# Two-layer routed transformer block: scores in groups of four and one projection bank in the second attention

## The diff under test

Scores go to four banks, and at every even step TensorE issues the scores of two steps, four heads, ahead of the transposes of P. One bank instead of two serves context transposes, keys and values; keys' second half waits for the evacuation of the first, and two tiles of values share the bank. x^T and q lie in the unused part of P^T's second bank: x is transposed in step 0 and queries are projected in step 2, both ahead of P's transposes, and ScalarE evacuates them right behind P^T. The matmuls with `turn` are gone: VectorE shuffles partitions, for keys after a GpSimd product with sin, for queries before the VectorE product with sin. The sign is now in the sin tables.

```diff
-        SCORE_BANK = tuple(k % 3 for k in range(15)) + (1,)
+        BANKS = 4
-        front = [pb(f"front{i}", [P, 512]) for i in range(2)]
+        front = pb("front", [P, 512])
-        q_ps = front[0][:, 0:DC * S]
-        q_turn_ps = front[0][:, DC * S:2 * DC * S]
+        q_ps = pt_ps[:, 1, NC1 * S:(NC1 + DC) * S]
+        xT_ps = q_ps.rearrange("p (j s) -> p j s", j=DC)
 # GpSimd
+                def k_sin(b, m):
+                    pool.wait_ge(Kb_ready, DC * b + m + 1)
+                    nc.gpsimd.tensor_tensor(out=Ks[:, m, :], in0=Kb[:, m, :], in1=sin, op=ALU.mult).then_inc(Ks_ready, 1)
                         q_cos(f)
+                        k_sin(f, 0)
                         k_cos(f, 0)
                         q_add(f, other)
+                        k_sin(f, 1)
+                        k_add(f, other, 0)
                     if is_within(g):
                         x_rstd(g)
                     if is_within(f):
-                        k_add(f, other, 0)
                         k_cos(f, 1)
 # ScalarE
                         pT_evacuate(b, s)
+                        if is_within(b + 1):
+                            beside_pT(b + 1, s)        # s == 0: x^T; s == 2: q
                         exp_of_step(b, turn_of, s + 1, 1)
 # TensorE
-                def turn_queries(b): ...
-                def turn_keys(b, m): ...
                 def front_step(b, s):
+                    if s in (0, 1):
+                        c_transposes(b, s)
+                    if s in (2, 3):
+                        keys(b, s - 2)
+                    if s == 4:
+                        values(b, 0)
+                        values(b, 1)
                     if s == 6:
                         values(b, 2)
+                def beside_transposes(b, s):
+                    if s == 0:
+                        x_transposes(b)
+                    if s == 1:
+                        pe.wait_ge(xT_ready, b + 1)
+                    if s == 2:
+                        queries(b)
+                    if s == 3:
+                        pe.wait_ge(Qb_ready, DC * (b + 1))
                     for k in (2 * s, 2 * s + 1):
-                        wait(pe, masked, H1 * b + bank_before(k) + 1)
+                        wait(pe, masked, H1 * b + k - BANKS + 1)
                 def transposes(b, s):
                     wait(pe, PT_ready, STEPS * b + s)
+                    if is_within(b + 1):
+                        beside_transposes(b + 1, s)
                 def body(b, turn_of):
                     for s in range(STEPS):
-                        score_of_step(b, turn_of, s + 2)
+                        if s % 2 == 0:
+                            score_of_step(b, turn_of, s + 2)
+                            score_of_step(b, turn_of, s + 3)
                         transposes(b, s)
 # VectorE
                 def q_turn(b, turn_of):
-                    dve.wait_ge(q_turned, b + 1)
+                    wait_apart(dve, Qb_ready, DC * (b + 1), dve_tally)
+                    v.stream_shuffle(Qs[:, :, :], Qb[:, :, :], turn)
+                    v.drain()
                 def k_turn(b, turn_of, m):
-                    v.tensor_tensor(KT[:, turn_of, m, :], front[1 - m][:, 0:SC], sin, ALU.mult).then_inc(k_turn_read, 1)
+                    wait_apart(dve, Ks_ready, DC * b + m + 1, dve_tally)
+                    v.stream_shuffle(KT[:, turn_of, m, :], Ks[:, m, :], turn).then_inc(k_turn_read, 1)
-                    if s in (6, 7):
-                        v_evacuate(b, turn_of, s - 6)      # and tile 2 in step 0 of the next batch
+                    if s == 5:
+                        v_evacuate(b, turn_of, 0)
+                        v_evacuate(b, turn_of, 1)
+                    if s == 7:
+                        v_evacuate(b, turn_of, 2)
```

More of the change, by code:

```diff
@@ L1750, in attention_1 @@
     X, mask_all = res["X"], res["mask_all"]
-    ident, turn = con["ident"], con["turn"]
+    ident = con["ident"]
+    turn = [c + HD1 // 2 if c % HD1 < HD1 // 2 else c - HD1 // 2 for c in range(32)]
     cos, sin, causal = con["cos"], con["sin"], con["causal"]
@@ L1779, in head_of @@
             return 8 * m + 2 * j + o
[L1781 to L1785, removed]
         def three_terms(high, low, right_high, right_low):
@@ L1810, in attention_1 @@
         Kc = sb("Kc", [P, DC, SC])
+        Ks = sb("Ks", [P, DC, SC])
         KT = sb("KT", [P, 2, DC, SC])
@@ L1813, in attention_1 @@
         Qc = sb("Qc", [P, 2, DC, S])
+        Qs = sb("Qs", [P, DC, S])
         QT = sb("QT", [P, 2, 2, DC, S])
@@ L1831, in attention_1 @@
         tT = sb("tT", [P, DC, S])
-        scores_ps = [pb(f"scores{i}", [P, 512]) for i in range(3)]
+        scores_ps = [pb(f"scores{i}", [P, 512]) for i in range(BANKS)]
         pt_ps = pb("pt", [P, 2, 512])
-        front = [pb(f"front{i}", [P, 512]) for i in range(2)]
+        front = pb("front", [P, 512])
         tail_ps = pb("tail", [P, 512])
@@ L1841, in attention_1 @@
         logits_ps = tail_ps[:S, 480:480 + E]
-        xT_ps = front[0][:, 0:DC * S].rearrange("p (j s) -> p j s", j=DC)
-        q_ps = front[0][:, 0:DC * S]
-        q_turn_ps = front[0][:, DC * S:2 * DC * S]
+        q_ps = pt_ps[:, 1, NC1 * S:(NC1 + DC) * S]
+        xT_ps = q_ps.rearrange("p (j s) -> p j s", j=DC)
         pool_tally = res["pool_tally"]
@@ L1867, in attention_1 @@
         v_done = sem("v_done")
-        k_turned = sem("k_turned")
-        q_turned = sem("q_turned")
+        Ks_ready = sem("Ks_ready")
         Kb_ready = sem("Kb_ready")
@@ L2022, in _ @@
                 pool.wait_ge(weights_in, 16 * N_WEIGHTS)
[L2023 to L2026, removed]
+                gather(0)
+                x_rstd(0)
+                add_bo(0)
+                gather(1)
+                k_sin(0, 0)
+                k_sin(0, 1)
+                x_rstd(1)
+                add_bo(1)
                 q_cos(0)
@@ L2047, in cT_evacuate @@
                     act.wait_ge(cT_done, DC * b + c + 1)
-                    nc.scalar.activation(ctxT_h[:, c, 0:SC], front[1][:, 0:SC], ACT.Copy).then_inc(c_high, 1)
+                    nc.scalar.activation(ctxT_h[:, c, 0:SC], front[:, 0:SC], ACT.Copy).then_inc(c_high, 1)
                 def q_evacuate(b):
@@ L2060, in k_evacuate, with beside_pT @@
                     act.wait_ge(k_done, DC * b + m + 1)
-                    nc.scalar.activation(Kb[:, m, :], front[1 - m][:, 0:SC], ACT.Identity, bias=bk[:, m:m + 1], scale=1.0).then_inc(Kb_ready, 1)
+                    nc.scalar.activation(Kb[:, m, :], front[:, 0:SC], ACT.Identity, bias=bk[:, m:m + 1], scale=1.0).then_inc(Kb_ready, 1)
                 def front_step(b, s):
[L2064 to L2069, removed]
+                    if s in (1, 2):
+                        cT_evacuate(b, s - 1)
                     if s in (3, 4):
                         k_evacuate(b, s - 3)
+                def beside_pT(b, s):
+                    if s == 0:
+                        xT_evacuate(b)
+                    if s == 2:
+                        q_evacuate(b)
                 def rT_evacuate(b):
@@ L2125, in _ @@
                     front_step(0, s)
+                    beside_pT(0, s)
                 exp(0, 0, 0)
@@ L2137, in x_transposes @@
                     pe.wait_ge(q_in_ready, b + 1)
-                    wait(pe, V_ready, NC1 * (b - 1) + 2)
+                    wait(pe, Qb_ready, DC * b)
                     for c in range(DC):
@@ L2150, in c_transposes @@
                     for t, (k0, n) in enumerate(CTX_TILES):
-                        last = nc.tensor.transpose(front[1][:, k0:k0 + n], ctx_in[:n, t, c * P:(c + 1) * P], ident[:n, :n])
+                        last = nc.tensor.transpose(front[:, k0:k0 + n], ctx_in[:n, t, c * P:(c + 1) * P], ident[:n, :n])
                     last.then_inc(cT_done, 1)
@@ L2159, in queries @@
                     last.then_inc(q_done, 1)
-                def turn_queries(b):
-                    pe.wait_ge(Qb_ready, DC * (b + 1))
-                    mm(q_turn_ps, turn, Qb[:, :, :].rearrange("p m s -> p (m s)"), start=True, stop=True).then_inc(q_turned, 1)
                 def keys(b, m):
@@ L2167, in keys @@
                     if m == 1:
-                        pe.wait_ge(q_turn_read, b + 1)
+                        pe.wait_ge(Kb_ready, DC * b + 1)
                     ms = slice(m * P, (m + 1) * P)
@@ L2172, in keys @@
                     for n, (w, x) in enumerate(terms):
-                        last = mm(front[1 - m][:, 0:SC1], w, x, start=(n == 0), stop=(n == len(terms) - 1))
+                        last = mm(front[:, 0:SC1], w, x, start=(n == 0), stop=(n == len(terms) - 1))
                     last.then_inc(k_done, 1)
-                def turn_keys(b, m):
-                    pe.wait_ge(Kb_ready, DC * b + m + 1)
-                    mm(front[1 - m][:, 0:SC], turn, Kb[:, m, :], start=True, stop=True).then_inc(k_turned, 1)
                 def values(b, j):
[L2181 to L2184, removed]
+                    if j == 0:
```

(46 more changed lines are left out.)

## The computation

```python
x = x + xattn_0(...); x = x + ffn_0(...)
# second attention
q = rope(reshape(layernorm(x) @ wq.T + bq)); k = rope(reshape(ctx @ wk.T + bk))
v = reshape(ctx @ wv.T + bv)
#   rope(x) = x * cos + concat(-x2, x1) * sin     x1, x2: the halves of a head's 16 channels
scores = einsum('bhqd,bhkd->bhqk', q, k) / sqrt(16) + causal + padding
x = x + einsum('bhqk,bkhd->bqhd', softmax(scores), v) @ wo.T + bo
x = x + ffn_1(...)            # top-2 routed experts
```

## The kernel as it stood

| | value |
|---|---|
| median of 3 runs | 2655.36 us (2654.96 to 2658.22) |
| the profiled execution | 2653.2 us, span 2651.4 us |
| TensorE busy | 2462.6 us, 93% |
| VectorE busy | 1634.6 us, 62% |
| ScalarE busy | 1321.2 us, 50% |
| GpSimd busy | 713.8 us, 27% |
| scores of attention 1 (L2257) | 1024 matmuls, 221.8 us busy |
| transposes of P (L2273) | 1536 matmuls, 230.1 us busy |

### Profiler output for the unedited kernel

How to read it: one execution, slowest core, us unless ns; L and a number is a source line. 1 busy time by engine, 2 the same in 40 slices (tenths; PEclk the granted TensorE clock), 3 DMA queues, 4 the chain that set the end, 5 groups by cost and what they waited for, 6 DMA issues and landing times. The chain is left out here.

```text
span 2651.4 us, 58913 instructions
## 1 busy us (share of the span) xinstructions
PE 2462.6 (93%) x19256; PEld 1916.8 (72%) x19256; DVE 1634.6 (62%) x4923; ACT 1321.2 (50%) x3330; POOL 713.8 (27%) x785
## 2 busy tenths in 40 slices
PE   5999999999999969969999999999972999999998
PEld 4777777777777759957777777777751788878887
DVE  4666666666666545536666666666746566666653
ACT  3555555555555535526777777777741233323331
POOL 0121121121121142023333333333310243334442
PEclk9999999999999969979999999999975999999999
DMA  5100100000000024410100010010010233323321
GB/s 151 64 16 20 46 16 20 14 17 19 14 21 14 6 79 136 139 32 26 32 24 29 29 31 24 28 31 29 24 63 5 75 78 73 76 77 80 80 31 18
DMA packets 115130, 118.25 MB, mean 45 GB/s; under 512 B 32660, under 2 KB 104188, under 8 KB 114940
## 3 DMA queue, kind: packets, MB, share of 16 engines
q1 hardware_dynamic: 76128, 93.87, 11.4%
q0 software_dynamic: 38912, 23.18, 4.7%
HBM read 90.58 MB, written 26.21 MB: 44 GB/s over the span
## 5 line engine op out<-in xcount | busy, mean ns | idle before, releaser
L2369 DVE CUSTOM_DVE_ANT_0 a_prob<-a_scores,a_mask 100x361 f32<-100x361 f32 x512 | 251.6, 528 | 92.3 <-PE a_scores L2257 74.0
L2093 ACT ACTIVATE a_prob<-a_prob,a_low 100x361 f32<-100x361 f32 x512 | 301.0, 589 | 10.4 <-DVE a_low L2369 10.4
L2273 PEld LDWEIGHTS a_pt<-ident,a_prob 100*121 100x121 f32 x1536 | 186.3, 187 | 139.3 <-issue 95.9
L2109 ACT ACTIVATE a_PT<-a_pt 121x600 f32<-121x600 f32 x256 | 172.0, 672 | 176.4 <-PE a_pt L2273 172.8
L1372 POOL DMA_INDIRECT out_x<-e_y,e_token_of x64 | 136.2, 2128 | 354.8 <-ACT e_y L1536 337.9
L2273 PE MATMUL a_pt<-ident,a_prob 100*121 100x100 f32 x1536 | 230.1, 286 | 1.4 <-ACT a_PT L2109 1.3
L2257 PE MATMUL a_scores<-a_KT,a_QT 32*100 32x361 f32 x1024 | 221.8, 511 | 5.5 <-POOL a_KT L1992 4.8
L423 ACT ACTIVATE a_prob<-a_prob,a_low 100x461 f32<-100x461 f32 x256 | 173.7, 679 | 95.0 <-DVE a_low L755 95.0
L1522 ACT ACTIVATE e_sg<-e_gate 128x500 f32<-128x500 f32 x128 | 75.4, 589 | 285.8 <-PE e_up L1453 268.7
L755 DVE CUSTOM_DVE_ANT_0 a_prob<-a_scores,a_mask 100x461 f32<-100x461 f32 x256 | 153.2, 637 | 103.6 <-PE a_scores L606 95.8
L1715 DVE TENSOR_TENSOR e_sg<-e_sg,e_up 128x500 f32<-128x500 f32 x128 | 86.3, 674 | 186.3 <-ACT e_sg L1522 185.9
(11 more groups left out here) (310 smaller groups left out, 6732.3 us busy)
## 6 DMA issues: line engine op xcount, KB each, us to landing
a_ctx_in<-in_ctx SPq DMA_DIRECT2D x64, 256.0 KB, 2.7
raw_up<-in_W SPq DMA_DIRECT2D x8, 1024.0 KB, 10.1
raw_down<-in_W SPq DMA_DIRECT2D x8, 1024.0 KB, 5.4
raw_up<-in_pre SPq DMA_DIRECT2D x8, 1024.0 KB, 5.0
raw_gate<-in_gate SPq DMA_DIRECT2D x8, 1024.0 KB, 8.1
raw_down<-in_post SPq DMA_DIRECT2D x8, 1024.0 KB, 12.2
a_ctx_in<-in_ctx SPq DMA_DIRECT2D x64, 105.0 KB, 2.4
disp<-zero SPq DMA_DIRECT2D x2, 2000.0 KB
```

The source lines that it names most:

```text
L2093: nc.scalar.activation(prob[:, k % 8, 0:SC], prob[:, k % 8, 0:SC], ACT.Exp, bias=low[:, k % 8:k % 8 + 1], scale=-1.0, accum_out=rsum[:, tu ...
L2109: nc.scalar.activation(PT[:, PT_SLOT[s], :, :], pt_ps[:KC1, :, 0:NC1 * S], ACT.Copy).then_inc(PT_ready, 1)
L2273: last = nc.tensor.transpose(pt_ps[:KC1, r, c * S:(c + 1) * S], prob[:, k % 8, c * KC1:(c + 1) * KC1], ident[:S, :S])
L2369: v.tensor_tensor_reduce(out=prob[:, k % 8, 0:SC], in0=scores_ps[SCORE_BANK[k]][:S, 0:SC], in1=mask[:, turn_of, :], scale=1.0, scalar=FLT_ ...
```

## Timing with the edit

Run time went down by 1.0%.

The kernel took 2629.89 us (2627.46 to 2631.58), against 2656.36 us before: a ratio of 0.990, 95% interval 0.989 to 0.992. The profiled execution took 2629.78 us, its span is 2628.0 us. It is 26.5 us faster, where 68 were forecast, and lies above the range.

What follows compares the result with a forecast made beforehand. TensorE was taken to set the time at 24.2 us a batch; savings less waits gave 22.3, 1.9 less, or 59 us over 31 intervals. The stated sum was 2655 - 68 = 2587 us, 2543 to 2628 in 8 of 10 cases.

Steps and rivals of the forecast that it cites:

- The turn matmuls save 1.7 us: On TensorE, dropping the query turn (0.43 us) and two key turns (0.65 us each counted) saves 1.7 us a batch.
- Four heads take 1.05 us, where two pairs take 1.56: TensorE's scores issued in fours: a second head costs only about 0.1 us; four such groups save 2.0 us a batch.
- Waits for the minima and the values' evacuations, 0.9 us: Scores of four wait for the last VectorE step's minima, behind query's shuffle or values' evacuations: about 0.9 us lost in all.
- The loop of P^T's evacuation, exponential and transposes gives back 0.5 us: P^T's one pair of banks makes a 1.90 us loop; odd steps fall to or below it, losing about 0.5 us.
- Queries and their evacuation cost 0.4 us: Queries now sit between scores and transposes, their evacuation ahead of an exponential: 0.4 us of the saving lost.
- VectorE's and GpSimd's added work fits their idle time: The work added on VectorE and GpSimd fits their idle time; no cost was given for it.
- TensorE's own work: TensorE's work falls from 24.2 to about 20.5 us a batch; 2541 us if the order costs nothing.

## Review

### Why the prediction was wrong: the banks were not free when the four scores came

The change made the kernel 26.5 us faster, 2656.4 to 2629.9. The prediction said 68, and 27 to 112 as its range. The main cause of the shortfall: scores issued four at a time need all four banks freed by VectorE's minima, which come last in VectorE's steps; that cost 2.3 us a batch of waiting where 0.9 were forecast. The second: the odd steps, left without scores, no longer cover two round trips through ScalarE and VectorE, some 1.6 us a batch, where the prediction had 0.9 for its loop and its queries together. With scores issued in pairs again and all else of the change kept, the kernel took 2616.2 us; with the shuffles as the only change to the kernel before, 2614.5. So the shuffles bring all of the gain and more, and the grouping takes 13.7 us back. The prediction's own terms came to 1.9 us a batch and 59 us, which is 2596; the other 9 of its 68 us had no term.

Point by point, per batch of the second attention (24.20 us before, 23.58 after):

- *The turn matmuls save 1.7 us.* Right in kind and nearly in size: shuffles alone brought 1.48 us a batch and 41.7 us in all. TensorE had no idle time before, so nearly all of what it sheds counts.
- *Four heads take 1.05 us, where two pairs take 1.56.* Too cautious, by luck on the side that hides the next error: it forecast 2.0 us a batch, and 6.2 to 3.2 are 3.0. Where the banks are free, four heads took 0.80 us, and two 0.78. A head's matmuls use 32 rows, where the key turns used 128. The Trainium skill, TensorEngine Tiling (Array Packing), Theoretical Speedup, gives the bound: a dimension of at most 32 allows a speedup of up to four. The trace agrees: twice the heads took 0.02 us more.
- *Waits for the minima and the values' evacuations, 0.9 us.* This is the step that failed. The score groups of steps 4, 6 and 0 took 1.91, 1.41 and 1.33 to 1.46 us and not 0.80: 2.3 us of waiting. So the groups with their waits saved 0.7 us a batch against the kernel before, and not 2.0 less 0.9. The minima of step 3 stood behind VectorE's wait of 1.30 us for the evacuated query, its turn and the mixing of x. Two runs show that VectorE is what they wait for. With VectorE's minima ahead of its other work in steps 3, 5 and 7, the groups of steps 4 and 6 took 0.79 and 0.91, a batch 22.64 us, and the kernel 2613.8; half of the 1.7 us of waits returned as a wait for the router's input, which VectorE then wrote later. With exponentials and minima both leaving out 181 of 361 columns it took 2593.7, while exponentials alone cut so left it at 2628.1. The Trainium skill, TensorEngine Tiling (Array Packing), PSUM Bottleneck, puts the general case: tiling speeds up TensorE but not the evacuation of PSUM, which may become the bottleneck. The trace agrees: TensorE's four scores in 0.80 us meet four minima of 527 ns, one after another.
- *The loop of P^T's evacuation, exponential and transposes gives back 0.5 us.* Not borne out as the loop: with exponentials 152 ns shorter each, a batch still took 23.58 us. What odd steps lost is largely something else that the prediction never named. The second half of the context's transposes waits for VectorE to have read the first from the only projection bank, and no scores stand between: 1.60 us from P's transposes to it, 0.72 with pairs, so 0.88 us a batch. With the output projection moved into that gap, on top of the minima first, a batch fell by another 0.41 us.
- *Queries and their evacuation cost 0.4 us.* Right in kind, too small: in step 3 P's transposes started 0.3 us late behind the query's evacuation and took 0.4 us longer, since an exponential stood behind it too. With pairs neither showed. These 0.7 us are read from the traces and no run isolated them. The rest of the new layout of banks, with pairs, took 23.01 us a batch against 22.72 for the shuffles alone: 0.29 us.
- *VectorE's and GpSimd's added work fits their idle time.* It fits in sum and not in place. With the shuffles alone TensorE stayed busy throughout. In the changed kernel VectorE was busy 73% of the time, but its work runs in order, and most of its added 0.8 us a batch stands right ahead of the minima of step 3: the query's shuffle and product took 383 and 918 ns, where the product alone had taken 575; each key's shuffle took 565 ns for 530 before.

Added up per batch: 1.5 us from the turns, less 0.3 for the layout, plus 0.9 from groups instead of the eight pairs at 6.4, less 0.9 and 0.7 for the two round trips, are 0.5 us, against 0.62 measured.

With both orders mended (minima first, and the output projection in the gap of step 1) a batch took 22.23 us and the kernel 2590.0, where the prediction took TensorE's own work to be 20.5 a batch. What remains wasn't taken apart by runs; in that trace TensorE still waits for the router's input (0.62 to 0.75 us), for VectorE's normalised output (0.36), in step 0's scores (1.3 us instead of 0.8) and in step 3.

### What to carry to other kernels

Packing matmuls into groups pays only if the banks that a group needs come free together: look at what the engine that frees the last of them does just before, and put the freeing work first in that step. Work taken out of a step may have been covering a round trip through other engines (here 0.88 us), so draw the step that is left without it. Time a large change's parts alone; here one part did more than the whole.

### What the runs showed of the hardware

- Four float32 matmul pairs on 32 rows each occupied 0.80 us for 361 columns, and two of them 0.78. The other two are almost free.
- VectorE's product with sin for the query, from SBUF, took 918 ns (mean of eight) in the changed kernel and 575 in the kernel with the shuffles alone, for the same shape. In the first, GpSimd's product ran beside it. One instance each, first the changed kernel's GpSimd, then VectorE and GpSimd with the shuffles alone:

```profile
1344.96 1.02 POOL L1972 TENSOR_TENSOR a_Qc<-a_Qb,pack 128x400 f32<-128x400 f32 x1 [8.01 <-ACT a_Qb L2060]
```

```profile
1345.84 0.57 DVE L2352 TENSOR_TENSOR a_QT<-a_Qs,pack 128x400 f32<-128x400 f32 x1
```

```profile
1346.35 0.82 POOL L1992 TENSOR_TENSOR a_Ks<-a_Kb,pack 128x361 f32<-128x361 f32 x1 [2.17 <-ACT a_Kb L2072]
```

  In the changed kernel GpSimd's product (1344.96 to 1345.98) overlaps VectorE's (1345.51 to 1346.43); in the other it began after VectorE's had nearly ended. No run isolated that GpSimd's product beside it is the cause.
- TensorE's granted clock can undo a gain. With the minima first, TensorE was idle for 13.7 of 193.6 us instead of 8.5, and six of some thirty batches were longer by 1.6 to 4.0 us, 14 us together; in the first of them the clock stood at 0.51, the 1.2 GHz level, for 10 us. In the kernel before and in the changed one no steady batch was longer. The same idle stretch stood in batches that kept the full clock, so what tips it was not shown.
